# A transformer block with routed experts on one core: a separate list of words ahead of batch 0, x loaded first, constant rows by DMA, bias products over 128 rows

### What is the reference?

```python
xn = layernorm(x)
q, k, v = (xn @ Wq + bq), (xn @ Wk + bk), (xn @ Wv + bv)      # 16 heads of 8
q, k = rope(q), rope(k)
att = softmax(where(causal, q @ k.T / sqrt(8), -1e10))
x = x + layernorm((att @ v) @ Wp + bp)
xf = layernorm(x)
scores = softmax(xf @ gate_w + gate_b); top_vals, top_idx = top_k(scores, 2)
h = xf @ w1[e] + b1[e]; g = xf @ w3[e] + b3[e]                # e over 16 experts
y = sum over the two chosen e of weight_e * ((silu(h) * g) @ w2[e] + b2[e])
z = (silu(xf @ sw1 + sb1) * (xf @ sw3 + sb3)) @ sw2 + sb2
out = x + layernorm(y + z)
```

### What does the change do?

There is a second list, `START`, which is walked once, in round -1, in place of the four rounds of `ORDER` ahead of batch 0; its suffix @ gives a word's offset. The load of x[0] is issued as the first DMA, ahead of the ten loads of weights, and the waits on the weights move from the head of each engine's program to the first words that read them; the fold of bv into bp becomes a word too. The two memsets over 32 rows of `k4` on DVE are replaced by two DMAs of three rows each from a tile of ones. The three bias products run over all 128 rows, of which the further ones are zero (for the places: 128 rows with 1/128 of the value each), so three small tiles are cleared. The wait of ACT's queue on x ahead of its loads is gone. The diff, without the places where only the loop's list changes:

```diff
--- before.py
+++ after.py
@@ -95,6 +95,12 @@
 )
+START = (
+    "stats@1 rstd@1 X@1 sin0@1 sin1@1 normal@1 sin2@1 sin3@1 Q@1 cos@1 splits@1 fold@1 stats@2 R@1 rstd@2 "
+    "third0@1 third1@1 sin0@2 V sin1@2 T@1 second@1 normal@2 X@2 Q@2 sin2@2 cos@2 sin3@2 stats@3 R@2 normal@3 T@2 "
+    "X Q p0 p1 p2 rstd@3 p3 p4 third0@2 p5 cos second@2 sin0 p6 p7 p8 sin1 p9 p10 sin2 third1@2 p11 stats sin3 "
+    "p12 R T p13 p14 M0 normal p15 rstd third0 p16 p17 second p18 third1 p19 mask0.0@1 "
+)
 DRAIN = (
@@ -104,7 +110,7 @@
               rX=-1, rL=-1, choose=-1, rexp=-1, chosen=-1, K=-2, place=-2, U=-2, G=-2, H=-2, D=-2, d=-2)
-FIRST, LAST = -4, 0
+FIRST, LAST = -1, 0
 GROUPED = ("s", "v", "mask", "heads")
@@ -152,7 +158,7 @@
 
-STEPS, REST = schedule(ORDER), schedule(DRAIN)
+FRONT, STEPS, REST = schedule(START), schedule(ORDER), schedule(DRAIN)
 
@@ -409,9 +415,9 @@
         onesb = sb("onesb", [P, P], BF16)
-        bias_rows = sb("bias_rows", [NPART * E, 2 * INTER], BF16)
-        blk_own = sb("blk_own", [NPART * E, NBLK], BF16)
-        sb2_rows = sb("sb2_rows", [NPART, P], BF16)
+        bias_rows = sb("bias_rows", [P, 2 * INTER], BF16)
+        blk_own = sb("blk_own", [P, NBLK], BF16)
+        sb2_rows = sb("sb2_rows", [P, P], BF16)
         bias_f = view(prob[0], F32, [WIDE])[0:E + 1]
@@ -507,6 +513,7 @@
         ones_filled = sem("ones_filled")
+        rows_cleared = sem("rows_cleared")
         p_done = sem("p_done")
@@ -568,6 +575,7 @@
         def _(sp):
+            sp.dma_start(xt[:], x_v[0]).then_inc(x_in, 16)
             for w, s in ((wqkv[:, 0:P], Wq), (wqkv[:, P:2 * P], Wk), (wqkv[:, 2 * P:], Wv), (wp[:], Wp)):
@@ -611,7 +619,7 @@
                     sp.dma_start(xr[:], x_v[i - 1]).then_inc(xr_in, 16)
-                if exists(i, 4):
+                if i > -4 and exists(i, 4):
 
@@ -632,7 +640,7 @@
                     if i < 0:
-                        sp.wait_ge(rows_filled, 2)
+                        sp.wait_ge(rows_filled, 32)
                     sp.wait_ge(parts_out, 16 * (i + 3))
@@ -657,7 +665,7 @@
 
-            for i in range(FIRST, B + 2):
+            for i in range(-4, B + 2):
                 body(i)
@@ -817,6 +825,8 @@
                         if n == 0:
+                            if b == 0:
+                                pool.wait_ge(weights_in, N_W)
                             pool.wait_ge(qk_biased, b + 1)
@@ -842,7 +852,6 @@
             pool.wait_ge(ident_ready, N_IDENT)
-            pool.wait_ge(weights_in, N_W)
             iterations(pool, body)
@@ -892,7 +901,9 @@
 
-            act.wait_ge(x_in, 16)
+            act.wait_ge(ident_ready, N_IDENT)
+            for n in range(2):
+                act.dma_start(k4[n][ROWS:SROWS, :, :], free_ap(onesb[0:NPART, :], [[0, NH * NT], [1, P]])).then_inc(rows_filled, 16)
             act.dma_start(bias_f[0:E, 0:INTER], b1).then_inc(bias_in, 16)
@@ -906,26 +917,26 @@
                     act.dma_start(col[0:m, c:c + 1], v[at:at + m].rearrange("(h o) -> h o", o=1)).then_inc(f_fw, 16)
-            act.wait_ge(ident_ready, N_IDENT)
             act.dma_start(sorted_d[E * CAP:, :].rearrange("(n p) c -> p n c", p=P),
...
             def body(i):
-                if i == -1:
-                    act.wait_ge(bias_split, 1)
-                    for r in range(NPART):
-                        act.dma_start(bias_rows[r * E:(r + 1) * E, :], bias_parts[0:E, r, 0:2 * INTER]).then_inc(bias_kept, 16)
-                        act.dma_start(sb2_rows[r:r + 1, :], bias_parts[E:E + 1, r, 2 * INTER:]).then_inc(bias_kept, 16)
                 if i == 0:
                     act.wait_ge(bias_kept, 16 * 2 * NPART)
-                for step in (STEPS if i < B else REST):
+                for step in (FRONT if i < 0 else STEPS if i < B else REST):
                     if not exists(i, step.offset):
...
                         unit = wide[WIDE_RING.buffer(b, step)]
-                    if step.what == "s":
+                    if step.what == "splits":
+                        act.wait_ge(bias_split, 1)
+                        act.wait_ge(rows_cleared, 3)
+                        for r in range(NPART):
+                            act.dma_start(bias_rows[r * E:(r + 1) * E, :], bias_parts[0:E, r, 0:2 * INTER]).then_inc(bias_kept, 16)
+                            act.dma_start(sb2_rows[r:r + 1, :], bias_parts[E:E + 1, r, 2 * INTER:]).then_inc(bias_kept, 16)
+                    elif step.what == "s":
                         kb, hs_ = P2_UNITS[n]
@@ -1043,13 +1054,9 @@
                 nc.vector.memset(vext[n][:, :, :, HS:HS + 1], 1.0).then_inc(filled, 1)
+            for rows in (bias_rows, sb2_rows, blk_own):
+                nc.vector.memset(rows[:], 0.0).then_inc(rows_cleared, 1)
             dve.wait_ge(filled, 4)
-            for n in range(2):
-                nc.vector.memset(k4[n][64:96, :, :], 1.0).then_inc(rows_filled, 1)
-            dve.wait_ge(weights_in, N_W)
-            nc.vector.tensor_copy(bv_all, free_ap(bv_col[:], [[0, P]])).then_inc(bv_spread, 1)
-            dve.wait_ge(bv_projected, 1)
-            nc.vector.tensor_tensor(bp_bc[:], bp_bc[:], misc[:, 0:P], ALU.add).then_inc(bp_folded, 1)
             ln1 = Steps(xn_step, LN_STEPS)
@@ -1144,7 +1151,7 @@
                 dve.wait_ge(ident_ready, N_IDENT)
-                nc.vector.tensor_copy(regionb[:], region[:]).then_inc(region_ready, 1)
+                nc.vector.tensor_scalar(regionb[:], region[:], 1.0 / P, None, ALU.mult).then_inc(region_ready, 1)
 
@@ -1166,7 +1173,8 @@
                 dve.wait_ge(p_past, 1)
-                nc.vector.scalar_tensor_tensor(out=blk_own[:], in0=iota_blk[0:NPART * E, :], scalar=last_blk[:, 1:2], in1=past[:],
+                dve.wait_ge(rows_cleared, 3)
+                nc.vector.scalar_tensor_tensor(out=blk_own[0:NPART * E, :], in0=iota_blk[0:NPART * E, :], scalar=last_blk[:, 1:2], in1=past[:],
                                                op0=ALU.is_ge, op1=ALU.subtract).then_inc(p_owned, 1)
@@ -1180,16 +1188,21 @@
             def body(i):
-                if i == -2:
-                    splits()
-                for step in (STEPS if i < B else REST):
+                for step in (FRONT if i < 0 else STEPS if i < B else REST):
                     if not exists(i, step.offset):
...
                         unit = wide[WIDE_RING.buffer(b, step)]
-                    if step.what == "place":
+                    if step.what == "splits":
+                        splits()
+                    elif step.what == "fold":
+                        dve.wait_ge(weights_in, N_W)
+                        nc.vector.tensor_copy(bv_all, free_ap(bv_col[:], [[0, P]])).then_inc(bv_spread, 1)
+                        dve.wait_ge(bv_projected, 1)
+                        nc.vector.tensor_tensor(bp_bc[:], bp_bc[:], misc[:, 0:P], ALU.add).then_inc(bp_folded, 1)
+                    elif step.what == "place":
                         dve.wait_ge(k_ranked, b + 1)
@@ -1363,14 +1380,11 @@
         def _(pe):
-            pe.wait_ge(weights_in, N_W)
             pe.wait_ge(ident_ready, N_IDENT)
             pe.wait_ge(filled, 4)
-            pe.wait_ge(bv_spread, 1)
-            nc.tensor.matmul(misc[:, 0:P], bv_all, wp[:], start=True, stop=True).then_inc(bv_projected, 1)
 
             def body(i):
-                for step in (STEPS if i < B else REST):
+                for step in (FRONT if i < 0 else STEPS if i < B else REST):
                     if not exists(i, step.offset):
@@ -1378,7 +1392,10 @@
                         wide_free(pe, b, step)
-                    if step.what == "K":
+                    if step.what == "fold":
+                        pe.wait_ge(bv_spread, 1)
+                        nc.tensor.matmul(misc[:, 0:P], bv_all, wp[:], start=True, stop=True).then_inc(bv_projected, 1)
+                    elif step.what == "K":
                         pe.wait_ge(r_chosen, b + 1)
@@ -1386,7 +1403,7 @@
                         every = lambda ap, count: free_ap(ap, [[0, count], [1, E]])
-                        nc.tensor.matmul(o, onesb[0:1, :], every(regionb[0:1, :], NK), start=True, stop=False)
+                        nc.tensor.matmul(o, onesb[:], every(regionb[:], NK), start=True, stop=False)
                         nc.tensor.matmul(o, before[:], chosen[e][:, 0:NK, :].rearrange("p c e -> p (c e)"), start=False, stop=False)
@@ -1426,7 +1443,7 @@
                         o = score[SCORE_RING.buffer(b, step)]
-                        nc.tensor.matmul(o[:], onesb[0:NPART, :], free_ap(sb2_rows[:], [[0, NT], [1, P]]), start=True, stop=False)
+                        nc.tensor.matmul(o[:], onesb[:], free_ap(sb2_rows[:], [[0, NT], [1, P]]), start=True, stop=False)
                         for t in range(NT):
@@ -1509,6 +1526,8 @@
                     elif step.what == "Q":
+                        if b == 0:
+                            pe.wait_ge(weights_in, N_W)
                         pe.wait_ge(xnT_ready, b + 1)
```

### What does the profiler show before the change?

How to read it: one execution, slowest core, us unless ns; L and a number is a source line. 1 busy time by engine, 2 the same in 40 slices (tenths; PEclk the granted TensorE clock), 3 DMA queues, 4 the chain that set the end, 5 groups by cost and what they waited for, 6 DMA issues and landing times.

```text
span 1341.8 us, 27111 instructions
## 1 busy us (share of the span) xinstructions
PE 1152.1 (86%) x8520; PEld 692.2 (52%) x8520; DVE 962.0 (72%) x2388; ACT 728.7 (54%) x1569; POOL 821.3 (61%) x1047
## 2 busy tenths in 40 slices
PE   1379999999999999999999999999669999999900
PEld 0245555645556455564555655654345666666600
DVE  6467898888888888888888887775324555555567
ACT  0115666566675666756666576677424444444424
POOL 1533457667576775766667575567654666666667
PEclk9558999999999999999999999999869999999955
DMA  3223323313323132331333213324123344333266
GB/s 80 85 88 92 87 84 89 96 50 98 109 82 96 49 99 94 96 97 50 96 93 99 85 54 102 95 62 128 41 67 84 103 115 127 108 110 100 85 191 193
DMA packets 135319, 126.08 MB, mean 94 GB/s; under 512 B 17337, under 2 KB 126219, under 8 KB 130571
## 3 DMA queue, kind: packets, MB, share of 16 engines
q1 hardware_dynamic: 122358, 104.54, 26.9%
q0 software_dynamic: 8704, 18.11, 3.8%
q10 hardware_dynamic: 4116, 1.71, 0.5%
HBM read 78.06 MB, written 45.42 MB: 92 GB/s over the span
## 4 chain that ended last, share of the span: by engine, by line
PE 67%; DVE 18%; issue 5%; POOL 2%; ACT 1%; DMA 1%; SPq 1%; ACTq 0%; POOLq 0%; DVEq 0%
PE wide L1483 9%; PE score L1444 8%; PE heads_ps L1454 8%; PE wide L1600 8%; PE wide L1419 6%; DVE mx L1257 5%; PE wide L1485 4%; PE score L1432 3%; DVE xn L1080 3%; PE wide L1598 3%; PE wide L1581 2%; PE wide L1582 2%; DVE s_h L1205 2%; PE score L1572 2%; PE misc L1462 2%
## 5 line engine op out<-in xcount | busy, mean ns | idle before, releaser
L935 ACT ACTIVATE values<-score 128x512 f32<-128x512 f32 (+1 forms) x704 | 375.9, 557 | 195.8 <-PE score L1444 188.8
L1257 DVE TENSOR_REDUCE mx<-wide 128x2 f32<-128x1024 f32 (+3 forms) x384 | 390.3, 1042 | 58.8 <-PE wide L1485 54.1
L814 POOL TENSOR_SCALAR_AFFINE_SELECT values<-values 128x512 f32<-128x512 f32 x256 | 176.4, 696 | 241.2 <-ACT values L935 238.3
L1483 PE MATMUL wide<-qk 72*128 72x512 bf16 (+3 forms) x1024 | 248.5, 310 | 22.9 <-DVE mx L1257 21.1
L1444 PE MATMUL score<-qk 75*128 75x512 bf16 (+3 forms) x1024 | 240.1, 304 | 1.7 <-ACT values L935 1.3
L869 POOL DMA_INDIRECT token_scratch<-spread,e_id x144 | 141.0, 979 | 101.0 <-DVE spread L1302 74.5
L1485 PE MATMUL wide<-maskneg,identb 128*128 128x128 bf16 x1024 | 200.4, 225 | 0.0
L1454 PE MATMUL heads_ps<-values 128*32 128x512 f32 (+3 forms) x2048 | 187.6, 444 | 0.5 <-issue 0.3
L1444 PEld LDWEIGHTS score<-qk 75*128 75x128 bf16 x1024 | 84.5, 97 | 143.3 <-ACT values L935 71.7
L803 POOL DMA_INDIRECT sorted_scratch<-zr,places x128 | 132.2, 1033 | 40.6 <-issue 29.4
L1483 PEld LDWEIGHTS wide<-qk 72*128 72x128 bf16 x1024 | 102.0, 100 | 90.9 <-DVE mx L1257 32.0
(11 more groups left out here) (187 smaller groups left out, 2022.6 us busy)
## 6 DMA issues: line engine op xcount, KB each, us to landing
qk<-parts_scratch SPq DMA_DIRECT2D x192, 192.0 KB
parts_scratch<-spread SPq DMA_DIRECT2D x16, 768.0 KB, 8.7
qk<-sorted_scratch SPq DMA_DIRECT2D x144, 66.0 KB, 1.9
front<-token_scratch SPq DMA_DIRECT2D x16, 512.0 KB, 4.0
xt<-attn_x SPq DMA_DIRECT2D x16, 256.0 KB, 7.3
xr<-attn_x SPq DMA_DIRECT2D x16, 256.0 KB, 8.8
x_scratch<-z SPq DMA_DIRECT2D x16, 256.0 KB, 6.9
shared_scratch<-s_out SPq DMA_DIRECT2D x16, 256.0 KB, 8.7
```

The lines of the kernel that those rows point to most:

```text
L814: nc.gpsimd.affine_select(out=prob[n][:, :, 0:P], in_=prob[n][:, :, 0:P], compare_op=ALU.is_ge, fill=0.0, base=0, pattern=[[0, HG], [1, P] ...
L935: nc.scalar.activation(free_ap(prob[kb][:, hs_[0], :], [[1, N * len(hs_)]]), score[SCORE_RING.buffer(b, step)][:, 0:N * len(hs_)], ACT.Exp ...
L1257: nc.vector.tensor_reduce(mx[:, h0:h0 + len(hs_), j:j + 1], src, axis=AX.X, op=ALU.max).then_inc(p1_max, 1)
L1483: nc.tensor.matmul(o, q4[e][0:ROWS, h, j * P:(j + 1) * P], k4[e][0:ROWS, h, 0:L], start=True, stop=False)
```

### What were the times without the change?

| | before |
|---|---|
| device time, median of 3 | 1343.19 us |
| profiled execution | 1343.57 us, span 1341.8 us |
| busy PE / DVE / ACT / POOL | 86% / 72% / 54% / 61% |
| chain that ended last | PE 67%, DVE 18%, issue 5%, POOL 2% |

### Faster or slower?

New time over old: 0.9751, so faster.

The kernel after takes 1310.72 us (median of 10 runs, 1302.64 to 1317.49) beside 1343.51 us (10 runs, 1342.91 to 1346.34) for the kernel before: a ratio of 0.9751, 95% interval 0.972 to 0.9781. The runs of the kernel after spread over 15 us, those of before over 3.4 us.

What follows compares the result with a forecast made beforehand. The prediction took one dependent chain to bound the 106 us start, with no engine full, and PE to be full in the blocks. Savings of 17.4 + 4.5 = about 22 us gave 1321 us, with a range of 1313 to 1331 us.

Steps and rivals of the forecast that it cites:

- the columns stay, so 128 rows cost the same, and the 144 blocks keep their pace: In the expert blocks: the bias product, 320 ns for 48 rows and 352 columns, costs the same over 128; pace unchanged.
- 22 us for the start: Ahead of the first exponentials' scores (106.08 us): 17.4 + 4.5 us removed, so first scores come at about 84 us.
- the removed memsets and the early x free DVE: At the start on DVE: batch 0's statistics begin at about 7.5 us instead of 24.92, 17.4 us earlier.
- hangs together and keeps its length: From batch 0's statistics to its stored parts: one dependent chain of unchanged length, passing on the 17.4 us.
- The further gain from the order of the new list: Last early Q's bias directly follows batch 1's transposes: some 4 to 5 us more, moving it from 74.06 to about 52.
- The stretch from there to the first score: From the last early Q's bias to the first score product: 32.0 us, mostly DVE's row maxima, kept unchanged.
- The strongest way to the other side: In the 144 blocks on a full PE: 0.2 us more per product gives back 29 us, about 1350 us; slower: chance 0.03.

### Why was the prediction wrong?

The measured time is 1310.7 us against 1343.5 before (ratio 0.9751, interval 0.972 to 0.9781); 1321 us was forecast, with 1313 to 1331 as the range.

**The step that failed: "the columns stay, so 128 rows cost the same, and the 144 blocks keep their pace".** The first half is right: the product over 352 columns took 320 ns over 48 rows and 311 over 128. The second half does not follow from it. A bias product over 48 rows between products over 128 keeps the weight loads from running ahead: the weight queue stood idle for 0.17 us ahead of its load and for 0.16 us ahead of the next one, in nearly every block. PE was full in this stage (busy for 100.0 of 100 us) and looked as if it had nothing left to give. With 128 rows the loads follow without a gap, and the interval of the blocks fell from 1.810 to 1.680 us, 18.6 us over 143 intervals. This is the main cause of the miss and the larger of the two causes of the gain, and it is shown by itself: with the wide products alone in the kernel before, the blocks took 239.5 us instead of 258.8, with the first score product still at 106.2 us. On top of the new start, the expert product's rows alone took the kernel from 1327.8 to 1308.6 us. With 64 rows in this product the wait was there in full, with 80 it was gone. The Trainium skill's page "TensorE: Matmul & The Clock Gate" says under "LDWEIGHTS (loading the stationary operand)" that rows do not change a load's duration; the trace agrees within 5 ns (93 ns for 48 rows, 98 for 128), and the cost lay in the wait beside the load, which that section does not mention.

Why the blocks gained only 0.13 us each: a block that no other engine holds up went from 1.82 to 1.52 us (from one weight load of the bias product to the next), but then other engines hold PE up. It was busy for 100.0 us of the 100 from 1060 to 1160 us before and for 94.8 after, so it is no longer the sole bound. Over the blocks DVE now waits 63.9 us for the routing weights that POOL prepares, where it waited 33.5 us before, and POOL's indirect stores of the blocks' results make up 16% of the chain that ended last, where they made up 1.3%.

**The same wait in the batches was not seen either.** Each batch has one such product over 1 row and one over 3. Wide, they shortened a batch in which the clock does not fall from 55.47 to 55.17 us, 4.8 us over 16 batches. In the profiled execution the batches took 833.6 us instead of 841.3; the further 2.9 us are falls of the clock to 1.2 GHz, 5 before and 3 after, at some 1.5 us each.

**The term that was mis-sized: 22 us for the start.** The first score product moved from 105.8 to 89.6 us, 16.2 us, and with the new start alone the kernel took 1327.8 us, 16.0 less than the 14 runs of the kernel before that were taken with it. That the removed memsets and the early x free DVE was right: its statistics of batch 0 began at 6.56 us instead of 24.92, where 7.5 had been forecast. The wrong step is that the work behind them, up to the store of batch 0's split q and k, "hangs together and keeps its length". It grew from 25.8 to 35.0 us. ACT was issuing DMAs until 17.0 us and then loaded its table for 1.28 us, so it copied the transposed x at 18.31 though PE had it at 11.8: that is 6.5 of the 9.2 us. Some 2.4 more went by on PE, which now has the fold of bv and the projection of v ahead of the transposes of the rotated q and k (they start 2.5 us after POOL is done, 0.14 before), and about 0.9 on POOL's longer rotations. This is read from the traces; no run moved these steps by themselves. Before the change ACT had the same issues and the same table load behind it by 20.0 us, while the transposed x came only at 30.3, since DVE's memsets stood ahead of it.

The further gain from the order of the new list was forecast as 4.5 us, and 4.5 came out (the bias of Q for batch 2 comes 13.7 us earlier, the store of batch 0's split q and k 9.2). The forecast had been reckoned onto 17.4 us and not onto 9.2, and the order was not tried alone, so that the two figures agree proves little. The stretch from there to the first score, forecast unchanged, gave 2.5 us more (32.0 to 29.5).

**How the errors add up.** The stages behind the start gave 26.8 us where nothing was forecast, the start 5.8 us less than the 22, and the median lies 10 us above the profiled execution. It is only because the last two work against the first that the time lies as near as 2.3 us to the range.

**Why the median shows less than the profile.** The profiled execution saves 43.0 us of span, the median 32.8 us. With the places' and the shared expert's products both wide, the clock of TensorE falls to 1.2 GHz in the batches more often, and for longer, in some executions. One, of the kernel with the expert product over 80 rows, needed 861.9 us for the batches at a mean granted clock of 0.95, the profiled kernel after 833.6 us at 0.99, with the same instructions: PE makes 11 equal waits of 1.50 us for DVE in both, and 11 of them were followed by a fall of some 7 us there, 3 by one of some 3 us here. With the shared expert's product narrow again the kernel took 1306.5 us, within 3.2 us over 5 runs; with all three wide it took 1302.6 to 1317.5 us. So this last product saves 3.4 us of the batches where the clock does the same, and in the medians the kernel with it is 4 us slower. That difference is not clear of noise: the ratios to the kernel before are 0.9722 (0.9709 to 0.9735) without it and 0.9751 (0.972 to 0.9781) with it. Why the falls come more often with this product is open; it wasn't tried alone.

**The strongest way to the other side** had been that wider products cost 0.2 us each, with 1350 us. It named the right term with the wrong sign; that they could become cheaper was not among the cases.

### What carries over to other kernels?

A matrix product over few rows can cost more than one over all 128: look in the weight queue for an idle stretch of 0.15 to 0.2 us at each change between the two, and fill the short operands with zero rows if they stand in a full stream. Such a stretch can also stand between two full loads, where more rows change nothing, so try one product at a time: here the expert product gave 19 us, while the shared expert's saved 3.4 us where the clock did the same and the kernels with it spread by 15 us and more. A PE that is busy all the time in the profile may still hold such waits, so "PE is full" is no proof that a stage keeps its pace. When a start is shortened, ask for each engine what it issues before its first real step: a queue of DMA issues that was hidden behind other engines' work can become the next bound.

### What had not been expected of the hardware

- A product over 48 or 64 rows between products over 128 makes both its own weight load and the next one wait (0.17 and 0.16 us beside the 48 and 64 rows of the expert product); one over 80, 88 or 89 rows does not. The step lies between 64 and 80.
- Single falls of the clock add up: at the same instructions and the same 11 waits of 1.50 us for the row maxima, 11 of these waits were followed by a fall of some 7 us, or 3 by one of some 3; the mean granted clock of the batches was 0.95 or 0.99, and they took 861.9 or 833.6 us.
